# First half of batch 0's query parts formed ahead of the keys' parts in the front of a transformer block

### What does this kernel compute?

```python
h = _layernorm(x, axis=-1) * (1 + ca) + sa
pre = silu(h @ Wpre + bpre)
logits = einsum('bnc,bmc->bnm', pre, pre) / sqrt(c)
q = (h @ Wq).reshape(b, n, 16, 8).transpose(0, 2, 1, 3)
k = (h @ Wk).reshape(b, n, 16, 8).transpose(0, 2, 1, 3)
score = einsum('bhnd,bhmd->bhnm', q, k) / sqrt(dh)
attn = softmax(pi[0] * logits[:, None] + score, axis=-1)
...
x = x + ga * (attention output @ Wproj + bproj + h)
h = _layernorm(x, axis=-1) * (1 + cb) + sb
x = x + gb * (shared expert + the top-1 routed expert)(h)
return x
```

### What was edited?

The same operations are issued in another order. On TensorE the first half of the queries is projected first, then both halves of the keys, then the second half of the queries. ScalarE and VectorE follow that order for the first part, the rest, the second part and the third part, and at the later stages the first half of the queries moves ahead of work that stood before it: on ScalarE its second part ahead of `deviations(1)`, on VectorE its third part ahead of the rests of the second halves. SyncE's and GpSimd's programs are untouched; SyncE waits for `cut0[0]`, `cut1[0]` and `cut2[0]` at 1 for the transfers into `qz`.

```diff
+PARTS_ORDER = ((0, 0), (1, 0), (1, 1), (0, 1))
...
 # tensor
             for half in range(2):
                 pe.wait_ge(hT_done[0], half + 1)
+                if half == 0:
+                    project_half(pe, 0, 0, Q_BANKS[0], w_dh[:, 0, :], q_mm)
                 project_half(pe, 0, half, K_BANKS[half], w_dh[:, 1, :], k_mm)
-            for half in range(2):
-                project_half(pe, 0, half, Q_BANKS[half], w_dh[:, 0, :], q_mm)
+            project_half(pe, 0, 1, Q_BANKS[1], w_dh[:, 0, :], q_mm)
...
 # scalar
-            for w in (1, 0):
-                for half in range(2):
-                    first_part(w, half)
+            for w, half in PARTS_ORDER:
+                first_part(w, half)
+            for w, half in PARTS_ORDER[:1]:
+                second_part(w, half)
             deviations(1)
-            for w in (1, 0):
-                for half in range(2):
-                    second_part(w, half)
+            for w, half in PARTS_ORDER[1:]:
+                second_part(w, half)
...
 # vector
-            for w in (1, 0):
-                for half in range(2):
-                    rest_of(w, half)
-            for w in (1, 0):
-                for half in range(2):
-                    third_part(w, half)
+            for w, half in PARTS_ORDER[:2]:
+                rest_of(w, half)
+            for w, half in PARTS_ORDER[:1]:
+                third_part(w, half)
+            for w, half in PARTS_ORDER[2:]:
+                rest_of(w, half)
+            for w, half in PARTS_ORDER[1:]:
+                third_part(w, half)
             inverse_deviations(1)
```

### What did one profiled run look like?

How to read it: one execution, slowest core, us unless ns; L and a number is a source line. 1 busy time by engine, 2 the same in 40 slices (tenths; PEclk the granted TensorE clock), 3 DMA queues, 4 the chain that set the end, 5 groups by cost and what they waited for, 6 DMA issues and landing times.

```text
span 627.9 us, 13105 instructions
## 1 busy us (share of the span) xinstructions
PE 566.8 (90%) x5169; PEld 304.7 (49%) x5169; DVE 447.4 (71%) x1338; ACT 358.0 (57%) x440; POOL 111.1 (18%) x121
## 2 busy tenths in 40 slices
PE   5798989999999999999999999999998659888880
PEld 4333645555455455545545545555544355347730
DVE  7689677889789789888978978998803686323323
ACT  2574767667766767676676676776793213223420
POOL 7710098700000310000000000000000000720054
PEclk9999999999999999999999999999998858999995
DMA  4555013124332540100101101010075000113323
GB/s 105 126 115 129 1 65 125 39 37 67 53 58 36 90 152 3 38 26 16 39 14 29 30 10 41 2 39 27 2 237 164 1 0 1 51 58 100 95 65 102
DMA packets 46179, 37.44 MB, mean 60 GB/s; under 512 B 4904, under 2 KB 42024, under 8 KB 45928
## 3 DMA queue, kind: packets, MB, share of 16 engines
q1 hardware_dynamic: 38424, 24.66, 15.1%
q0 software_dynamic: 2768, 9.61, 6.5%
q10 hardware_dynamic: 4928, 2.36, 1.3%
HBM read 23.90 MB, written 12.06 MB: 57 GB/s over the span
## 4 chain that ended last, share of the span: by engine, by line
PE 74%; DVE 12%; issue 4%; DMA 3%; ACT 3%; POOL 2%; SPq 0%; ACTq 0%; POOLq 0%; DVEq 0%
PE psum L605 15%; PE psum L500 15%; PE psum L409 10%; PE psum L419 10%; PE psum L376 5%; DVE junk L429 4%; PE psum L928 3%; PE psum L386 2%; POOL kd L842 2%; PE psum L855 2%; PE psum L514 2%; PE psum L863 2%; PE psum L857 1%; ACT work L670 1%; PE psum L1447 1%
## 5 line engine op out<-in xcount | busy, mean ns | idle before, releaser
L429 DVE CUSTOM_DVE_ANT_0 junk<-psum,logits 128x512 bf16<-128x512 f32 x512 | 340.5, 691 | 64.7 <-PE psum L409 30.9
L670 ACT ACTIVATE work<-psum 128x1024 f32<-128x1024 f32 x256 | 251.4, 1021 | 101.7 <-PE psum L605 101.0
L605 PE MATMUL psum<-qd,kd 128*128 128x256 bf16 x1024 | 155.7, 273 | 0.7 <-DMA qd<-cT 0.3
L500 PE MATMUL psum<-work,v_aug 128*9 128x256 f32 x2048 | 152.1, 380 | 0.0
L605 PEld LDWEIGHTS psum<-qd,kd 128*128 128x128 bf16 x1024 | 98.5, 98 | 50.7 <-issue 13.7
L409 PE MATMUL psum<-kd,qz 128*128 128x512 bf16 x286 | 109.6, 384 | 6.0 <-DMA qz<-work 3.1
L419 PE MATMUL psum<-kd,qz 128*32 128x512 bf16 x904 | 89.1, 384 | 5.8 <-DVE row_max L429 5.8
L500 PEld LDWEIGHTS psum<-work,v_aug 128*9 128x9 f32 x2048 | 51.4, 90 | 43.0 <-issue 3.8
L409 PEld LDWEIGHTS psum<-kd,qz 128*128 128x128 bf16 x286 | 27.7, 97 | 60.0 <-DVE row_max L429 44.7
L822 POOL MEMSET work<- 128x128 f32 x1 | 0.2, 210 | 264.5 <-PE psum L500 264.5
L419 PEld LDWEIGHTS psum<-kd,qz 128*32 128x32 bf16 x904 | 23.6, 94 | 47.2 <-DVE row_max L429 24.7
(11 more groups left out here) (205 smaller groups left out, 528.2 us busy)
## 6 DMA issues: line engine op xcount, KB each, us to landing
qd<-q_parts SPq DMA_DIRECT2D x24, 96.0 KB
sorted_tokens<-zero_rows POOLq DMA_DIRECT2D x8, 256.0 KB, 4.9
kd<-L_ffn_gate_up_proj SPq DMA_DIRECT2D x1, 2048.0 KB, 10.7
kd<-sorted_tokens SPq DMA_DIRECT2D x8, 256.0 KB, 2.8
expert_outputs<-kd ACTq DMA_DIRECT2D x8, 256.0 KB, 2.3
k_parts<-work SPq DMA_DIRECT2D x6, 256.0 KB, 4.0
qd<-q_parts SPq DMA_DIRECT2D x24, 64.0 KB
k_parts<-kd POOLq DMA_DIRECT2D x6, 256.0 KB, 2.7
```

The lines of the kernel that those rows point to most:

```text
L429: dve.tensor_tensor_reduce(out=junk[:, c % 2, :], in0=psum[:, S1B + c % 2, :], in1=logits[:, t % 2, nt, half * CH:(half + 1) * CH], scale= ...
L500: mm = pe.matmul(avp[32 * j:32 * j + DH + 1, g % 2, :], v_aug[:, vb, m, g * GH + j, :], probs[:, g % 2, j, m, :], start=(m == 0), stop=(m ...
L605: mm = pe.matmul(s2p[:, m, :], kd[:, b, h, keys], qd[:, h, :], start=False, stop=True, skip_group_check=True)
L670: act.activation(probs[:, g % 2, h % GH, 4 * st:4 * st + 4, :], s2p[:, 4 * st:4 * st + 4, :], ACT.Exp).then_inc(exp_done, 1)
```

### What were the times without the change?

| | |
|---|---|
| median of 3 runs | 639.83 us (632.01 to 640.95) |
| profiled execution, its own time | 629.68 us |
| its span | 627.9 us |
| mean granted TensorE clock | 0.963 |
| PE busy | 566.8 us (90%) |
| VectorE busy | 447.4 us (71%) |
| ScalarE busy | 358.0 us (57%) |
| GpSimd busy | 111.1 us (18%) |

### What did the forecast say?

The prediction took the transfers filling qz to limit the front. The first row-maximum chunk would start near 26.5 in place of 28.55 us, about 2 us gained, perhaps 1.5 of 640 kept: 638.3 us, range 630 to 641.8.

### Faster or slower?

New time over old: 0.9962, so close to no change.

The changed kernel takes 628.93 us (median of 22 runs, 626.17 to 636.28), the kernel before 630.99 us over 22 runs taken with them. The ratio is 0.9962 with a 95% interval of 0.9945 to 0.9979: faster by 2.4 us, within the 2% that was forecast, and clear of noise. In some executions this program, in any form, takes some 8 us longer, among them two of the three runs behind the 639.83 us of before and the profiled ones of the kernel with the third part's transfer alone held back and of the one with VectorE's stages in their old order; such runs are left out of every ratio.

The account below looks back on a forecast made before the run.

Parts of the forecast that it names:

- That qz sets the first score product: Front, 22 to 28 us: PE's first score product, at 27.60 us, had waited 3.1 us for the transfers filling qz.
- That the last transfer's issue counts: Transfers into qz: the last is issued near 20.9 us, about 1.3 us earlier, and is expected to land by 25.
- That the stores beside it stretched the last landing: Last qz transfer: landed 5.30 us after issue, DMA engines 95% busy because query and key part stores run beside it.
- That VectorE's idle time is the only price: VectorE in the front: idles from 18.1 to 19.8 us for the second cut; the whole is done near 23.8, not 22.33.
- That 1.5 us would be kept: After the front, paced by VectorE and PE: of about 2 us gained at the first row-maximum chunk, perhaps 1.5 is kept.
- The starting level: Whole kernel: the time before was taken as 640 us, from three runs 9 us apart, said to blur the gain.
- The way to the other side: Key loads pushed back by later keys and stores, or transfers no earlier: 1.4 us VectorE delay stays, time near 641.5 us.

### Why the direction was right and the time wrong

**Main cause.** The kernel is 2.4 us faster because the six transfers that put the first queries into qz start sooner: 0.68 us in place of 2.40 behind ScalarE's first cut, the forming of the first bf16 part, from which the fronts are measured (in the profiles at 16.35 us in place of 18.32). With only these transfers held back and everything else as changed, the kernel took 631.50 us, a ratio to the kernel before of 1.0017 (0.9993 to 1.0040) against the change's 0.9962 (0.9945 to 0.9979). That hold costs 3.5 us (0.0055 of 631), more than the change gained, as the held transfers start 3.26 us behind the first cut, 0.86 us later than in the kernel before. With PE's idle time filled by products whose results nobody reads, so that the clock stayed at full level in the front, the same hold moved the first row-maximum chunk by 3.06 us and the time by 3.0 us (0.9942 to 0.9989).

**That qz sets the first score product: right.** The prediction took the product's 3.07 us wait as the limit of the front. With the transfers early PE did not wait for them; held back, it waited 2.45 us again.

**That the last transfer's issue counts: wrong reason, right landing.** The prediction moved the last issue forward by 1.3 us, ahead of the stores of the query and key parts, and expected the landing by 25 us. It was issued at 20.69 us, and the last update of the semaphore that counts the six transfers comes at 25.20 us in the trace. But with the last transfer alone held to 22.22 us the kernel kept its gain (0.9962), and the landing came 3.00 us behind the issue, by the same semaphore; before it took 5.30 from 22.16. What stays nearly alike is the time from the first issue to the last landing: 9.14 us before (18.32 to 27.46), 8.85 in the changed kernel (16.35 to 25.20), 9.03 with all six held back (18.76 to 27.79), 9.51 with them held back and PE's idle time filled (18.67 to 28.18), 8.72 with VectorE's stages in their old order (16.12 to 24.84), and 9.76 even with the last transfer alone held back (15.46 to 25.22). The Trainium skill, "DMA: Bandwidth & Descriptors", Queues, rings and completion order, says that each DMA engine consumes the descriptors of one issuing queue in ring order; by that the row of six drains as one, as these numbers suggest.

**That the stores beside it stretched the last landing: not borne out.** With the last transfer alone held back the stores went out right behind it, from 22.95 us as before from 22.89, and it landed in 3.00 us in place of 5.30. With VectorE's stages in their old order it was issued 1.4 us ahead of the stores and still needed 4.38. What differed was when the five ahead of it had been issued.

**That VectorE's idle time is the only price: this step failed in the profile.** It was forecast at 1.7 us and came at 1.54. What was not foreseen is that PE then stands idle for 2.48 us, and that in this execution its clock fell to 1.2 GHz until near 25.5 us, so that the eleven products with the selection matrix, which bring the keys into kd, took 4.05 us in place of 2.54. The first head's keys were copied out by 26.06 where 25.1 was forecast, the second's by 27.78 for 26.4, the logits were ready at 28.11 for 26.1, and the first row-maximum chunk started at 28.14 for 26.5. With that idle time filled the clock stayed at full level and the chunk started at 25.87; the time was 627.17 us, ratio 0.9942 (0.9922 to 0.9963). The prediction also miscounted: the first half's third part is formed by the third of VectorE's eight subtractions, not the fifth, and five follow it, not four. With it in the fifth place, as with VectorE's stages in their old order, the last transfer goes out no later (5.02 us behind the first cut in both), and the clock stayed up: this part of the change bought nothing that the runs show.

**That 1.5 us would be kept: about right.** The measured gain is 2.4 us, and its interval, 1.3 to 3.5 us, holds the forecast. The profiled pair cannot show it: its first chunk moved by 0.41 us, and the spans are equal. Filling PE's idle time gained 1.8 us in the kernel before and 1.3 us in the changed one; the difference of 0.5 us is within the noise. With both filled the change is worth 1.8 us (0.9942 against 0.9971), close to the forecast, and its first chunk comes 1.69 us sooner after the first cut (10.78 against 12.47). Whether the remaining 0.6 us is the clock or chance is open, and so is what the fill gains in the kernel before, where the profiled front had the full clock without it.

**The starting level: the step that put the time outside the range.** The sum was 639.83 less 1.5, 638.3 us, with 630 as the lower end. The 639.83 was a median of three runs, 632.01, 639.83 and 640.95; over 22 runs the kernel before has 630.99. The profiled execution, at 629.68 us, had already said where the level lies, and the prediction used the spread only as something that blurs the gain. From 630.99 the same reasoning gives 629.5 us; measured was 628.93. The way to the other side went by the same level; its 1.4 us make 641.2, where 641.5 was written.

### What carries over to other kernels?

When several small transfers feed one consumer, look at the time from the issue of the first to the landing of the last: here it was 8.7 to 9.8 us, the latter with the last issue alone put off, so starting the row sooner paid more than readying the last one sooner. When work moves ahead, follow the engine that is left standing: VectorE's 1.54 us of waiting became 2.48 us of idle PE, and in the profiled execution the lower clock after it took 1.5 us more. When an experiment puts a thing back, check how far back it went: the hold here overshot by 0.86 us, which reads like a price of the rest of the change. And take the level of a time from all the runs that are there, the profiled one too, before adding a small difference to it.

### What was not expected of the hardware?

- An idle PE does not always cost its clock. After 2.48 us of idle time the granted clock fell in the changed kernel (to 0.51 in the mean of 22 to 24 us), and after 2.32 us with the last transfer alone held back (0.54 from 24 to 26 us); after 2.10 us and again 2.45 us with all six held back, and after 3.07 us in the kernel before, it stayed at 1.00.
- Useless products can pay: 26 products of 128 columns in PE's idle time took the kernel before from a ratio of 1 to 0.9971 (0.9953 to 0.9989), while the first chunk stayed where it was, 12.47 us after the first cut against 12.63. How they gain it is open.
- The same 64 KB transfer, issued at nearly the same time (22.16, 22.22, 22.25 and 22.16 us), landed after 5.30 us, after 3.00 us, after 5.54 us and after 6.01 us: the short one is that whose five forerunners had been issued 2.4 to 2.9 us sooner than those of the first.
